# Two activation steps of the fifth convolution block issued earlier in a state-space layer

### What is the reference?

```python
def _mamba2_block(h, wi, cw, cb, dtb, a_log, d_skip, nw, wo):
    zxbcdt = jnp.einsum('blc,pc->blp', h, wi)
    z, xBC, dt = ...                      # 512, 640 and 8 columns
    xBC = depthwise_conv(xBC, cw, taps=4) + cb
    xBC = jax.nn.silu(xBC)                # B and C: 128 channels, xs: 512
    # s = s * exp(dt * A) + dt * x * B ;  y = s . C, step by step over 1024 tokens
    y = ys + d_skip[:, None] * xs
    y = y * jax.nn.silu(z)
    y = y * jax.lax.rsqrt(jnp.mean(y * y, axis=-1, keepdims=True) + EPS) * nw
    return jnp.einsum('bld,cd->blc', y, wo)
...
for i in range(2):
    h = _mamba2_block(h, in_proj_w[i], ...)
```

### What does the change do?

In slot 3 ScalarE issues the tanh of block 4 of the step ahead directly behind the tanh of the gate, ahead of the scaled copy of the output of layer 0. VectorE issues the activation of block 4 directly behind that of block 3, ahead of `finish` (the sum of y and its product with the gate) instead of behind it. No operation is added or removed.

```diff
@@ ScalarE, chunk()
                     tanh_z(to_come)
                     if a.i == 2:
                         tanh_chunk(ahead, 1)
+                    elif a.i == 3:
+                        tanh_chunk(ahead, 4)
                     if k > 0 and before.l == 0:
                         scale_h(before)
                     if a.i == 1:
...
                         decay_factors(ahead)
                         take_in(ahead, 4, LO)
                         tanh_chunk(ahead, 2)
-                    elif a.i == 3:
-                        tanh_chunk(ahead, 4)
                     copy_x(to_come)
@@ VectorE, chunk()
                     elif a.i == 3:
                         activate(ahead, 3)
+                        activate(ahead, 4)
                     finish(a)
-                    if a.i == 3:
-                        activate(ahead, 4)
                     if k > 0 or begun:
                         if before.l == 1:
                             residual(before)
```

### Where does the old version spend its time?

How to read it: one execution, slowest core, us unless ns; L and a number is a source line. 1 busy time by engine, 2 the same in 40 slices (tenths; PEclk the granted TensorE clock), 3 DMA queues, 4 the chain that set the end, 5 groups by cost and what they waited for, 6 DMA issues and landing times. The chain is left out here.

```text
span 5087.4 us, 53686 instructions
## 1 busy us (share of the span) xinstructions
PE 4111.4 (81%) x16379; PEld 2537.8 (50%) x16379; DVE 3118.3 (61%) x4584; ACT 1367.1 (27%) x2562; POOL 1897.0 (37%) x1382
## 2 busy tenths in 40 slices
PE   6999999999999999899968422204888849999999
PEld 3555555555555555466655221102444436666666
DVE  5777776777776767444454799996777722221122
ACT  3444444444444444122212000000000012222222
POOL 3454445544554554000000389825787500000000
PEclk9999999999999999899977655556989969999999
DMA  3000000000000000111000100010001100000000
GB/s 100 5 5 5 5 5 7 5 5 5 5 5 5 5 5 5 40 37 45 29 7 0 66 16 0 0 8 5 7 7 7 5 34 10 11 8 8 8 8 12
DMA packets 91651, 71.20 MB, mean 14 GB/s; under 512 B 34326, under 2 KB 85338, under 8 KB 90970
## 3 DMA queue, kind: packets, MB, share of 16 engines
q1 hardware_dynamic: 80090, 65.10, 4.4%
q0 software_dynamic: 11264, 2.91, 1.0%
HBM read 49.88 MB, written 9.44 MB: 12 GB/s over the span
## 5 line engine op out<-in xcount | busy, mean ns | idle before, releaser
L1969 PE MATMUL se_b<-se_spread,se_is_lane 128*128 128x512 f32 (+1 forms) x1056 | 466.9, 582 | 111.1 <-DVE se_spread L1892 111.1
L2257 DVE SCALAR_TENSOR_TENSOR m_z<-m_by,m_gate_in,m_z 128x256 f32<-128x256 f32 x256 | 123.9, 484 | 672.9 <-PE m_by L2169 672.9
L639 POOL TENSOR_TENSOR x_skip<-x_tok,d_half 128x512 f32<-128x512 f32 x129 | 182.7, 1416 | 773.0 <-ACT x_tok L530 773.0
L2160 PE MATMUL m_bh<-m_tokT,gs_w 128*128 128x512 f32 x1024 | 453.7, 596 | 0.0
L2169 PE MATMUL m_by<-gs_w,m_hid 128*128 128x256 f32 x2048 | 452.5, 379 | 0.0
L2169 PEld LDWEIGHTS m_by<-gs_w,m_hid 128*128 128x128 f32 x2048 | 386.6, 190 | 65.3 <-issue 15.3
L771 DVE SCALAR_TENSOR_TENSOR x_act<-raw,cw,x_act 128x512 f32<-128x512 f32 x396 | 379.3, 962 | 53.8 <-ACT x_act L485 47.9
L1969 PEld LDWEIGHTS se_b<-se_spread,se_is_lane 128*128 128x128 f32 x1056 | 204.7, 208 | 304.7 <-issue 304.7
L281 PE MATMUL bank<-hT,w_in 128*128 128x512 f32 x660 | 311.8, 603 | 2.0 <-ACT hT L467 1.2
L2225 ACT ACTIVATE m_hid<-m_bh,gs_b 128x512 f32<-128x512 f32 x256 | 176.0, 687 | 509.3 <-PE m_bh L2160 509.3
L2160 PEld LDWEIGHTS m_bh<-m_tokT,gs_w 128*128 128x128 f32 x1024 | 194.0, 191 | 223.5 <-issue 221.0
(11 more groups left out here) (339 smaller groups left out, 7962.4 us busy)
## 6 DMA issues: line engine op xcount, KB each, us to landing
m_w<-in_W SPq DMA_DIRECT2D x32, 512.0 KB, 4.2
bc_act<-bc SPq DMA_DIRECT2D x132, 64.0 KB, 2.1
X<-in_x SPq DMA_DIRECT2D x8, 1024.0 KB, 11.1
out<-X SPq DMA_DIRECT2D x16, 512.0 KB
gs_edge<-in_edges SPq DMA_DIRECT2D x1, 4096.0 KB
te_b_word<-in_edges SPq DMA_DIRECT2D x1, 4096.0 KB, 22.3
gs_w<-in_W SPq DMA_DIRECT2D x8, 512.0 KB
se_src_row<-gs_src_rows,se_src_at POOLq DMA_INDIRECT x176, 2.9
```

Of the source, the lines that this page charges most:

```text
L1969: mm = nc.tensor.matmul(bank[i][:, 0:w], is_lane[u][:, c, :], row[:, o:o + w], start=False, stop=False, skip_group_check=True)
L2160: mm = nc.tensor.matmul(bank_h[g % 2][:, :], w1[:, e, k, m * P:(m + 1) * P], tokT[:, k, :], start=(k == 0), stop=(k == KC - 1))
```

### How fast was the old version?

| | |
|---|---|
| time, median of 3 runs | 5093.05 us (5088.93 to 5098.41) |
| the profiled execution | 5089.18 us, span 5087.4 us |
| PE (TensorE) busy over the span | 4111.4 us, 81% |
| DVE (VectorE) | 3118.3 us, 61% |
| POOL (GpSimd) | 1897.0 us, 37% |
| ACT (ScalarE) | 1367.1 us, 27% |
| 90 to 2300 us of the span: PE, DVE, POOL, ACT busy | 2063.33, 1530.20, 992.06, 972.43 us |
| granted TensorE clock, 90 to 2300 us | 0.97 of full speed |

### What was predicted before the run?

The prediction took TensorE to bound the Mamba-2 stage, idle in slot 3 of each step. Gains of 54 us in layer 0 and 32 us in layer 1, 86 us together, gave 5007 us, range 4982 to 5045 us.

### Faster or slower?

New time over old: 0.9849, so faster.

| | before | after |
|---|---|---|
| time, median | 5091.18 us (4 runs, 5088.93 to 5098.41) | 5015.53 us (4 runs, 5010.99 to 5019.12) |
| ratio | | 0.9849, 95% interval 0.9831 to 0.9866 |
| span of the profiled execution | 5087.4 us | 5017.3 us |
| last transposes of line 304 start at | 2021.3 us | 1951.5 us |

The kernel is faster by 75.7 us (1.5%). The forecast was 5007 us, in a range of 4982 to 5045 us. In the traces the span is 70.1 us shorter, and the Mamba-2 stage has given 69.8 us of them by its last transposes; behind the stage nothing moved.

A forecast was written before the change was run, and what follows sets the result against it.

The forecast's parts named there:

- TensorE's wait for the last activation bounds these slots: Mamba-2 stage, slot 3: TensorE's transposes of x wait for block 4's activation, 28 times, 66.6 us in all.
- TensorE runs slower behind the idle time, by its clock: Slot 3, transposes through span matmuls: 4.73 us against 3.55 us in the next slot; some 1.1 us comes back.
- Layer 0, 3.4 us a slot, 54 us: Slot 3 of layer 0: 2.55 us idle time plus 1.1, less 0.25 for the scaled copy, over 16 slots.
- Layer 1, 2.0 us a slot, 32 us: Slot 3 of layer 1: 2.28 + 1.1 - 1.0 (wait for the residual update) - 0.4 (GpSimd's add), over 16 slots.
- the activation's 0.7 us fit into VectorE's idle time ahead of the sum of y: Slot 3, VectorE: block 4's activation, 0.7 us, fits into 1.29 us of idle time ahead of the sum of y.
- GpSimd's add may stretch by 0.4 us beside it: Slot 3 of layer 1: GpSimd's add may take 0.4 us longer beside the early activation.
- The way to the other side: Late tanh or slower add delays sum of y and residual update 0.4 us in 32 slots: 5106 us; slower 0.03.

### Why was the prediction right, and what it missed in layer 1?

The main cause: TensorE stood idle for 1.9 to 2.6 us in each of 32 slots, waiting for the activation of block 4, and behind this idle time its granted clock fell to half in 27 of them. The change ends this wait fully in layer 0 and shortens it in layer 1. Of about 70 us in the traces some 30 come, by estimate, from the clock (27 falls became 9, at about 1.6 us each) and the other 40 from less waiting.

- **That TensorE's wait for the last activation bounds these slots: right.** The wait went from 66.6 us to 7.5 us in the traces, new waits of 16.9 us (layer 1) and 6.0 us (layer 0) came up at the next matmul, and the stage became 70 us shorter.
- **That TensorE runs slower behind the idle time, by its clock, and that this comes back too: right, though not in all slots.** The traces show a granted clock of 0.50 where the matmuls were slow and of 1.00 in a quiet slot. With the old order and twelve transposes of the identity in the gap, the falls went from 27 to 0 and the kernel took 5048.96 us instead of 5092.32 us. The forecast put the cost of a fall at 1.1 us; it is 1.6 us, as the next slot that it was measured against had a wait of 0.57 us of its own. The Trainium skill (page "TensorE: Matmul & The Clock Gate", section "What's actually happening") describes a gate that sets this clock by how busy the engine has lately been, with half rate after idle time; by that rule filling the gap should bring the full rate back, and the trace with the filler agrees, with a clock of 1.00 over 1855 us.
- **Layer 0, 3.4 us a slot, 54 us: right.** The trace has 234.5 - 179.4 = 55.1 us, and the kernel with the change in layer 0 alone was 62.2 us faster, 55.3 us of it in these slots. That the sum fits so closely is partly luck: a fall costs 1.6 us and not 1.1, but only 13 of the 16 slots had one, which is 1.3 us a slot, and the scaled copy then holds the next matmul for 0.37 us and not 0.25. With ScalarE's half of the change alone (the tanh early) a slot takes 12.18 us, with VectorE's half alone (the activation early) 15.05 us, with both 11.21 us, against 14.96 us before: the tanh's new place brings three quarters of the gain, and the activation's brings the rest only together with it.
- **Layer 1, 2.0 us a slot, 32 us: too high.** The change in layer 1 alone brought 18.3 us, 1.1 us a slot. Both terms of the sum were mis-sized. For the wait the forecast took its length less what would be left of it and less 0.4 us, 2.28 - 1.0 - 0.4 = 0.9 us; in slots without a fall the last matmuls (line 355) start only 0.4 us earlier than in the old order. TensorE's idle time did shrink from 2.14 to 1.55 us in the median, but what counts is when the residual update hands the bank to the matmul behind the transposes, and the update moved up by 0.2 us only. For the clock the forecast took 1.1 us in every slot; two short waits in place of a long one still brought the clock down in 7 of the 16 slots, where it had fallen in 14 before, which by estimate gives back 0.7 us a slot.
- **That the activation's 0.7 us fit into VectorE's idle time ahead of the sum of y, and that GpSimd's add may stretch by 0.4 us beside it: wrong.** The add took 1.71 us before and after. The activation, which starts while the add runs, grew by 1.1 us to 1.75 us, used up the idle time and started the sum of y 0.3 us later. Of the 0.6 us by which the residual update would have moved up, this takes 0.3 us and the product with the gate, 0.12 us longer, another 0.1. The forecast's 0.4 us for the add came near the size of this by luck. With GpSimd's add cut to two columns in these slots the last falls went and the time dropped by another 24 us, to 4991.92 us; about 0.3 us of each slot of this is the activation's own, by estimate, and the rest is not separated.
- **That the profile before had shown it.** In the kernel before, in a slot of layer 0, the activation of block 3 started while GpSimd's product of line 654 ran and took 1.78 us; the same instruction took 0.69 us a few microseconds later with GpSimd idle. In the slot of layer 1 it took 0.73 us beside the same add, as it had started 0.14 us ahead of it. The price of the new place was there to be read, if one asks which of the two starts first; the forecast took the price of the old place.
- **The way to the other side, a later sum of y and residual update in all slots that TensorE then waits for, up to 5106 us: happened in part and cost no time.** The sum does come 0.3 us later. In layer 0 it has time to spare: with the add cut to two columns it started 0.9 us earlier (3.27 us into the slot instead of 4.18) and the slot kept its 11.20 us. In layer 1 TensorE does wait for the residual update now (1.07 us in the median), but the update is 0.2 us earlier than before, not later.

### What carries over to other kernels?

A wait of the bounding engine costs more than its own length when the clock falls behind it: compare the same matmuls behind the wait and in a quiet slot, and look at the granted clock of both stretches. When work is moved into another engine's idle time, take its duration from a place where the same neighbours run and start in the same order, not from where it stood before. Ask which wait comes last once the first is gone (here the bank that the residual update or the scaled copy must free), and count the gain from when the next instruction can start, not from the idle time that goes. Cheap filler on the engine that waits is a good test of how much of a gain is clock.

### What did the runs show of the hardware?

- The f32 activation on VectorE with two inputs in SBUF (128x512) takes 0.69 us alone and 1.67 to 1.78 us when it starts while an element-wise instruction of GpSimd runs; in a slot of layer 1 GpSimd's add ended at 1001.19 us and the activation at 1001.74 us. It is the one that starts second that grows: where the activation started 0.14 us ahead of the add, it took 0.73 us and the add 1.71 us, against 1.27 us in a slot of layer 0 in which no VectorE instruction of this kind ran ahead of it. The sum of y, which has one of its inputs in PSUM, kept its 0.68 us beside GpSimd's decay of the state, and the product with the gate, with both inputs in SBUF, took 0.81 us instead of 0.69 beside the end of the same one. The Trainium skill (page "GPSIMD Engine Reference", section "8. Key points") says that GpSimd shares its SBUF interfaces with VectorE and contends with instructions of it that have two SBUF inputs; the three instructions agree.
- Idle time of much the same length brought the clock down in some slots and not in others. In the changed kernel, short waits of 0.5 and 1.1 us in one slot of layer 1 did so in some: line 355 started 9.60 us into the slot without a fall and 11.25 us with one. The old waits of layer 1 (1.9 to 2.3 us) did so in 14 of 16 slots in the kernel before, and in 10 of 16 when layer 0 alone was changed. A single wait of 1.35 us in the median (the tanh alone early, layer 0) or of 1.13 us (behind the twelve transposes of the identity, layer 0) brought it down in none of 16 slots.
